# Grouped attention: causal mask added by VectorE on the scores, in place of mask products on TensorE

### What does this kernel compute?

```python
q = (x @ Wq).reshape(B, T, H, D).transpose(0, 2, 1, 3)      # H = 16
k = (x @ Wk).reshape(B, T, Hkv, D).transpose(0, 2, 1, 3)    # Hkv = 4, repeated to 16
v = (x @ Wv).reshape(B, T, Hkv, D).transpose(0, 2, 1, 3)
q, k = _apply_rope(q, cos, sin), _apply_rope(k, cos, sin)
att = jnp.einsum('bhtd,bhsd->bhts', q, k) / math.sqrt(D)
att = jnp.where(jnp.tril(jnp.ones((T, T), dtype=bool)), att, -jnp.inf)
att = jax.nn.softmax(att, axis=-1)
y = jnp.einsum('bhts,bhsd->bhtd', att, v).transpose(0, 2, 1, 3).reshape(B, T, H * D)
h = h + y @ Wo
```

### What was edited?

The identity in bf16 and the mask products go. The mask becomes one fp32 tile of 113 x 113. VectorE adds it to the scores and writes them to SBUF (`pr`), takes the maximum from there, and subtracts it in place. TensorE's next scores wait for the first of these three operations (`d_masked`) and no longer for the last (`d_sh`). Of the score products, each first of a pair now opens its own region of the bank.

```diff
-    idb = m.sb("idb", [P, P], BF16)
-    mask = m.sb("mask", [P, REP, T], BF16)
+    mask = m.sb("mask", [P, T])
...
         def shift(s, t):
+            tile = pr[t % 4][0:T, :, :, :]
             dve.wait_ge(t_sc, s + 1)
-            dve.tensor_reduce(top[0:T, :, :], scored, AX_X, ALU.max).then_inc(d_mx, 1)
+            wait(dve, t_tr, (s - 3) * 4)
+            dve.tensor_tensor(tile, scored, mask[0:T, :].unsqueeze(1).unsqueeze(1).to_broadcast([T, KV, REP, T]), ALU.add)\
+                .then_inc(d_masked, 1)
+            dve.wait_ge(d_masked, s + 1)
+            dve.tensor_reduce(top[0:T, :, :], tile, AX_X, ALU.max).then_inc(d_mx, 1)
             dve.wait_ge(d_mx, s + 1)
-            wait(dve, t_tr, (s - 3) * 4)
-            dve.tensor_tensor(pr[t % 4][0:T, :, :, :], scored, top[0:T, :, :].unsqueeze(3).to_broadcast([T, KV, REP, T]),
+            dve.tensor_tensor(tile, tile, top[0:T, :, :].unsqueeze(3).to_broadcast([T, KV, REP, T]),
                               ALU.subtract).then_inc(d_sh, 1)
...
-                    wait(pe, d_sh, s)
-                    for g in range(KV):
-                        pe.matmul(psc[0:T, g, 0:C], idb[0:T, 0:T], mask[0:T, :, :].rearrange("p r t -> p (r t)"),
-                                  start=True, stop=False)
+                    wait(pe, d_masked, s)
                 for r in (2 * half, 2 * half + 1):
                     for a in (0, 1):
                         for g in range(KV):
                             rows = slice(FR * g, FR * g + FR)
                             ins = pe.matmul(psc[0:T, g, r * T:(r + 1) * T], turned_q[b][rows, r, a, x, :],
-                                            turned_k[b][rows, a, x, :], start=False, stop=(r == REP - 1 and a == 1))
+                                            turned_k[b][rows, a, x, :], start=(a == 0), stop=(a == 1))
```

More of the change, by code:

```diff
@@ L1318, in grouped_attention @@
     t_sc = m.sem("t_sc")
+    d_masked = m.sem("d_masked")
     d_mx = m.sem("d_mx")
@@ L1378, in _ @@
         pool.memset(zero[:], 0.0).then_inc(g_zero, 1)
-        pool.memset(idb[:], 0.0).then_inc(g_made, 1)
         pool.memset(mask[:], 0.0).then_inc(g_made, 1)
-        pool.wait_ge(g_made, 2)
-        pool.affine_select(out=idb[:], in_=idb[:], compare_op=ALU.not_equal, fill=1.0, base=0,
-                           pattern=[[-1, P]], channel_multiplier=1).then_inc(g_made, 1)
+        pool.wait_ge(g_made, 1)
         pool.affine_select(out=mask[:], in_=mask[:], compare_op=ALU.is_ge, fill=-1e30, base=0,
-                           pattern=[[0, REP], [-1, T]], channel_multiplier=1).then_inc(g_made, 1)
+                           pattern=[[-1, T]], channel_multiplier=1).then_inc(g_made, 1)
         def rotate_keys(p, t):
@@ L1451, in _ @@
         dve.wait_ge(weights, 144)
+        dve.wait_ge(g_made, 2)
         def rotation(out, sem):
@@ L1500, in _ @@
         pe.wait_ge(weights, 144)
-        pe.wait_ge(g_made, 4)
         def project(w, cols):
```

### What does the profiler show before the change?

How to read it: one execution, slowest core, us unless ns; L and a number is a source line. 1 busy time by engine, 2 the same in 40 slices (tenths; PEclk the granted TensorE clock), 3 DMA queues, 4 the chain that set the end, 5 groups by cost and what they waited for, 6 DMA issues and landing times. The chain is left out here.

```text
span 4700.7 us, 58501 instructions
## 1 busy us (share of the span) xinstructions
PE 3740.4 (80%) x17806; PEld 2264.3 (48%) x17806; DVE 3095.3 (66%) x4004; ACT 1902.2 (40%) x3660; POOL 2340.8 (50%) x1696
## 2 busy tenths in 40 slices
PE   5778787777788787775888784899999996399990
PEld 2334333333334343332766663566666665366560
DVE  3999898989988899887566665566666655300112
ACT  4556565555555555552133331233333333221210
POOL 4676676666767766674222222344444331640325
PEclk7899898888898898889588886999999997599995
DMA  2000000000000000001211113000000002442656
GB/s 66 14 22 22 22 19 11 21 14 21 21 22 21 19 11 22 12 0 45 66 29 30 29 31 96 13 23 26 26 26 23 26 28 61 141 153 93 183 145 143
DMA packets 167140, 211.05 MB, mean 45 GB/s; under 512 B 15472, under 2 KB 151344, under 8 KB 166640
## 3 DMA queue, kind: packets, MB, share of 16 engines
q1 hardware_dynamic: 153424, 171.00, 12.0%
q0 software_dynamic: 12288, 33.57, 2.9%
q10 hardware_dynamic: 1184, 3.58, 0.2%
HBM read 137.52 MB, written 70.58 MB: 44 GB/s over the span
## 5 line engine op out<-in xcount | busy, mean ns | idle before, releaser
L324 POOL TENSOR_TENSOR m_dbu<-m_du,m_bs 128x904 f32<-128x904 f32 x512 | 1071.7, 2102 | 471.0 <-DVE m_hs L520 470.6
L520 DVE TENSOR_TENSOR_SCAN m_hs<-m_da,m_dbu 128x904 f32<-128x904 f32 x512 | 1042.2, 2036 | 58.5 <-ACT m_da L455 35.2
L639 PE MATMUL m_py<-m_hs,idf 128*128 128x452 f32 x2048 | 1001.1, 617 | 1.2 <-DVE m_hs L529 1.2
L455 ACT ACTIVATE m_da<-m_delta,m_nega 128x448 f32<-128x448 f32 x1024 | 605.8, 628 | 317.0 <-DVE m_hs L520 306.5
L529 DVE TENSOR_TENSOR m_hs<-m_hs,m_pc 128x904 f32<-128x904 f32 x512 | 560.8, 1095 | 55.1 <-PE m_pc L630 39.9
L639 PEld LDWEIGHTS m_py<-m_hs,idf 128*128 128x128 f32 x2048 | 441.2, 216 | 270.4 <-issue 251.8
L630 PE MATMUL m_pc<-m_bc,m_sel 96*128 96x452 bf16 x512 | 202.2, 395 | 373.9 <-DVE m_hs L529 373.9
L1412 POOL TENSOR_TENSOR ga_pr<-ga_pr,ga_rec 113x1808 f32<-113x1808 f32 x64 | 205.4, 3209 | 559.3 <-DVE ga_rec L1487 559.3
L2065 DVE COPY ex_ans<-ex_pd 128x512 f32<-128x512 f32 x32 | 22.1, 692 | 463.3 <-PE ex_pd L2118 463.3
L1483 DVE TENSOR_REDUCE ga_tot<-ga_pr 113x16 f32<-113x1808 f32 x64 | 130.3, 2036 | 295.1 <-ACT ga_pr L1428 295.1
L630 PEld LDWEIGHTS m_pc<-m_bc,m_sel 96*128 96x128 bf16 x512 | 50.3, 98 | 560.2 <-DVE m_hs L529 544.9
(11 more groups left out here) (259 smaller groups left out, 6679.1 us busy)
## 6 DMA issues: line engine op xcount, KB each, us to landing
e_wi<-in_ewi SPq DMA_DIRECT2D x16, 1024.0 KB, 5.1
e_wo<-in_ewo SPq DMA_DIRECT2D x16, 1024.0 KB, 7.8
m_patches<-in_patches SPq DMA_DIRECT2D x16, 768.0 KB, 5.7
places<-ga_zero SPq DMA_DIRECT2D x64, 128.0 KB, 1.7
ex_tok<-places SPq DMA_DIRECT2D x16, 512.0 KB, 8.8
answers<-ex_ans SPq DMA_DIRECT2D x16, 512.0 KB, 9.5
h<-m_fresh SPq DMA_DIRECT2D x16, 448.0 KB
m_h<-h SPq DMA_DIRECT2D x16, 448.0 KB
```

Of the source, the lines that this page charges most:

```text
L324: pool.tensor_tensor(dbu[i % 4][:], du[b][:, 2 * jp:2 * jp + 2].rearrange("p j s t -> p j (s t)"), bs[:, n, :].unsqueeze(1).to_broadcast([ ...
L455: ins = act.activation(da[i % 2][:, j * C:(j + 1) * C].rearrange("p (s t) -> p s t", s=QUAD)[:, :, 1:T], delta[b][:, 2 * jp + j, :, 1:T], ...
L520: dve.tensor_tensor_scan(cell[:].rearrange("p j c -> p (j c)"), da[i % 2][:, 0:2 * C], dbu[i % 4][:].rearrange("p j c -> p (j c)"), 0.0, A ...
L639: ins = pe.matmul(py[:, j, 0:C], idf[:, :], hs[i % 4][:, j, :], start=(n == 0), stop=(n == NS - 1))
```

### How long did it take before?

| what | value |
|---|---|
| median of 3 runs | 4713.95 us (4707.06 to 4719.04) |
| the profiled execution | 4702.47 us, span 4700.7 us |
| share of the span busy | PE 80%, DVE 66%, POOL 50%, ACT 40% |
| scores of the grouped phase, first to last row maximum | 2962.3 to 3895.5 us |
| stretch 3100 to 3200 us | PE busy 100.00 us, DVE 61.57, POOL 41.02, ACT 34.46; granted PE clock 1.00 |
| waits of PE for DVE's subtraction from 2960 to 3700 us | 7.8 us, 2 times, 5.4 us the longest |
| step from 3009.48 to 3023.81 us (no keys) | 14.33 us |
| start of four transposes to start of the 16 score products behind them | 1.35 us with the mask products between (3023.81 to 3025.16), 0.58 us without (3016.35 to 3016.93) |

### What did the forecast say?

TensorE was taken to bound the grouped phase. The terms 49 + 2 - 14 - 27 gave 10 us saved, up to 37 if the engines hardly hinder each other; the forecast lay between, nearer the first: 4698 us, range 4676 to 4715.

### Did it help?

About level: a run takes 0.49% less time than it did.

The changed kernel takes 4685.35 us (median of 7 runs, 4680.75 to 4693.63), the kernel before 4708.72 us on the same chips (7 runs, 4701.86 to 4719.04). The ratio is 0.9951, 95% interval 0.9939 to 0.9963: faster by 0.5%, some 23 us.

What follows compares the result with a forecast made beforehand.

Steps and rivals of the forecast that it cites:

- TensorE bounds the phase, and each sample gives back 0.77 us: Grouped phase: without mask products, score products follow the transposes sooner, about 0.77 us per sample, 49 us over 64 samples.
- The earlier release of the score banks: While the pipeline fills: score banks released earlier save about 2 us more.
- The key projection will start about 1.05 us late: Key projection: waits for the residual add behind VectorE's longer work, about 1.05 us late; 14 us for 13 quads.
- VectorE's subtraction and GpSimd's rotation will hold each other up behind every key step: Behind key steps: subtraction with two SBUF operands collides with GpSimd's rotations; 1.6 to 2.0 us per quad, 27 us for 15.
- The route to the other side: Collisions also delay exponentials and the rotation output products await: another 1.5 us per quad, time 4728 us; chance of slower 0.13.

### Why the prediction came near, and which step of it failed

The measured cause of the gain is the removal of 256 mask products from TensorE, which bounds this phase. With the products alone left out the kernel took 4667.14 us, 40 us less than before; the changed kernel keeps 23 us of that, and the pass that VectorE gained costs the rest. The forecast was 4698 us with a range from 4676 to 4715; 4685.35 us lies inside, but the largest of its costs was no cost at all. A key step is one of the steps, one in four, in which TensorE also projects the keys of four samples (a quad).

- **TensorE bounds the phase, and each sample gives back 0.77 us.** Right: steps without a key projection went from 14.39 to 13.62 us, at a granted clock of 1.00 on both sides.
- **The earlier release of the score banks saves 2 us more while the pipeline fills.** Not seen: from the phase's first product to the third sample's value products the changed kernel took 97.6 us, and the kernel with only the mask products left out, which has no such release, 97.8.
- **The key projection will start about 1.05 us late, because the residual add follows VectorE's longer work; 14 us.** Right: TensorE was idle for about 1.10 us ahead of the key projection, 13 times, 14.4 us together. With the residual add put ahead of the subtraction this wait went and the key steps fell from 18.3 to 17.15 us.
- **VectorE's subtraction and GpSimd's rotation will hold each other up behind every key step, and the next scores need the rotation almost at once; 27 us.** This is the step that failed. The first half held: the rotation took 2.96 us instead of 1.14. The second did not: the score products started at 3431.82 us while that rotation ran until 3432.98. They wait for a semaphore count that the last rotation of their own quad's queries reaches one step earlier; the rotation in the collision is the first of the next quad. With GpSimd's rotation of the keys cut short so that the two no longer met, the time was 4686.68 us, the same, and the steps kept their length. The Trainium skill, "SBUF — State Buffer", section "SBUF: two separate sides", says that a VectorE operation with two SBUF inputs and a GpSimd operation that reads SBUF exclude one another, the later one waiting for the whole instruction. The trace agrees (2.96 us is 1.14 and most of the subtraction's 2.04), but waiting of this kind has a price only where somebody waits for the engine that comes second.
- **What was missed: the rotation of the keys.** Taking TensorE's products out from between the key projection and the query projection brought TensorE to the second before VectorE had rotated the keys. It is idle there for 0.36 us in the trace and starts the query projection about 0.5 us late against the full gain: with the products alone left out most key steps took 17.14 to 17.42 us, and with a shorter rotation beside the early residual add most took 16.67 to 16.73. Over 14 quads that is 7 us.
- **What was missed: the end.** In the profiled run the granted clock of the last 30 us was 0.77 in the mean, with stretches at 0.50, where it had been 1.00 before; the last interval between two samples' value products and the tail behind the last of them are 2.9 us longer each. The forecast had no term for it. It is known from one execution of the changed kernel alone.
- **The sum.** By the measured terms it is 49 for the products, less 14 and 7 for the two waits and up to 6 for the end, about 22 to 28 us; the medians differ by 23 us, and in the two profiled executions the phase is 19.6 us shorter. The forecast's terms came to 10 us, and the time it named lay 16 us under the 4713.95 us it started from; the 27 us that were not there outweigh the 2 that did not show and the 7 and 6 that were missed. That the forecast came within 13 us of the measured time is in part luck: costs it had not seen stood in for about half of the one that did not exist, and the time it named had been set above its own sum in case the engines hindered each other less.

The route to the other side (the collision delays the exponentials, then the rotation that the output waits for) did not occur in the changed kernel. The route exists: with the residual add put first, the subtraction waited a microsecond for GpSimd, the output product 0.46 us for the rotation, and the steps behind the key steps took 14.07 to 14.20 us in place of 13.62 to 13.76.

Left open: why the clock fell in the drain. It was 1.00 there before, with the products alone left out, and with the residual add moved ahead in the changed kernel; it was 0.77 in the mean in the changed kernel, 0.86 with the key rotation on GpSimd cut short and 0.77 with the residual add ahead and the shorter rotation on VectorE. The third pass alone does not decide it, since one of the three at 1.00 has it. Nor does TensorE's own work: in the 44 us until just before the fall in the changed kernel it was busy 41.11 us with 400 products, with gaps of 0.64 us, and in the same 44 us of the kernel with only the mask products left out also 41.11 us with 400, and there the clock stayed at 1.00. There is one profile of each kernel.

### What carries over to other kernels?

When work goes from the engine that bounds a pipeline, look in each kind of step for the places where that engine will now arrive before its partner: the gain of the regular steps holds, and the rare step (here the key projection, one in four) pays it back. Work added to a partner engine costs only what stands behind it in that engine's order and is awaited, so a short operation that frees a shared buffer belongs ahead of the long one: here, moving the 0.41 us residual add ahead of a 2.04 us pass gave 9 us. Before charging a collision to the time, count the semaphore to see which instance of the operation the waiting engine needs.

### What did the runs show of the hardware?

- A VectorE subtraction with both operands in SBUF and a GpSimd addition of two SBUF operands ran one after the other in every quad where they met. With two GpSimd operations back to back, VectorE got in between them when it was already waiting (2.16 us for itself, 2.96 us for GpSimd's next); where both started within 0.01 us GpSimd went first, and VectorE took 3.06 us.
- The same two engines side by side did not slow each other when VectorE read one operand from PSUM: in the kernel before, all 64 subtractions took 2.04 us and GpSimd's rotations of keys and queries 1.13 to 1.17 us; 59 of the 64 overlapped with such a rotation.
- A pass over 113 x 1808 floats takes VectorE 2.03 to 2.04 us whether it reads PSUM and SBUF, SBUF alone, or two SBUF operands, and whether it reduces or not.
- The granted clock in the last 25 to 31 us of the phase was 1.00 in three kernels and 0.77 to 0.86 in the mean in three, where it changed between 0.50 (1.2 GHz) and 1.00 (2.4 GHz). Sixteen output products that began at 0.50 and ended while it rose took 5.31 us; at 1.00 they took 3.62.
